# A graph network on one core: three instead of two node tiles fetched by matmul in every second group

### Which function is being tuned?

```python
# block 0 (the first pass over the edges)
x_j = node_features[col]                                          # gather by dst
m = einsum('ei,ej,ijh->eh', x_j, edge_attr_8, W_msg_tp) * norm
m = silu(m) @ W_msg_lin * norm_lin
agg = segment_sum(m, row)                                         # scatter by src
u = silu(einsum('ni,nh,ihk->nk', node_features, agg, W_upd_tp) * norm_upd) @ W_upd_lin * norm_lin
x = layernorm(x + node_features + u)
# block 1: three layers (three more passes over the edges)
for Wn, bn, Wr, b in layers:
    w = relu(edge_attr_16 @ Wn + bn).reshape(E, 16, 16)
    msg = einsum('ei,eio->eo', h[src], w)                         # gather by src
    h = segment_sum(msg, dst) / max(count, 1) + h @ Wr + b        # scatter by dst
x = layernorm(x + h)
```

### What does the change do?

In the groups of buffer 1 (every second group) the matmul fetch takes three tiles, 5 to 7, instead of two; GpSimd gathers five tiles there instead of six. The groups of buffer 0 stay at two and six. All sizes follow from the one constant: a round has five fetched tiles (`SLOTS`) instead of four, so `hi_all`, `lo_all`, the built and stored columns, the masks and the index rows grow by a quarter, and the matmuls of `fetch` and `fetch_x` in a group of buffer 1 have 384 moving columns instead of 256. The places of the selected features in the PSUM tile `cnt` move from column 256 to column 384.

```diff
-FETCH_FROM = (6, 6)
+FETCH_FROM = (6, 5)
 N_FETCH = tuple(G - t for t in FETCH_FROM)
 SLOT = (0, N_FETCH[0])
 SLOTS = sum(N_FETCH)
...
             def copy_x(g, b):
                 act.wait_ge(S["x_selected"], upto(g - GROUPS, 1, 1))
-                nc.scalar.activation(xg[:, b, FETCH_FROM[b] * F:G * F], cnt[:, 256 + b * 2 * F:256 + b * 2 * F + N_FETCH[b] * F],
+                nc.scalar.activation(xg[:, b, FETCH_FROM[b] * F:G * F], cnt[:, 384 + b * 3 * F:384 + b * 3 * F + N_FETCH[b] * F],
                                      ACT.Copy).then_inc(S["x_copied"], 1)
...
                 for t in range(N_FETCH[b]):
-                    at = 256 + b * 2 * F + t * F
+                    at = 384 + b * 3 * F + t * F
                     last = nc.tensor.matmul(cnt[:, at:at + F], x_masked[:, SLOT[b] + t, :], select[:], start=True, stop=True)
```

### Where does the old version spend its time?

How to read it: one execution, slowest core, us unless ns; L and a number is a source line. 1 busy time by engine, 2 the same in 40 slices (tenths; PEclk the granted TensorE clock), 3 DMA queues, 4 the chain that set the end, 5 groups by cost and what they waited for, 6 DMA issues and landing times.

```text
span 3243.3 us, 72750 instructions
## 1 busy us (share of the span) xinstructions
PE 2840.2 (88%) x18946; PEld 2270.9 (70%) x18946; DVE 3025.1 (93%) x5570; ACT 2641.1 (81%) x4446; POOL 2242.7 (69%) x2359
## 2 busy tenths in 40 slices
PE   4888787777799999999988888888888888888887
PEld 3666666666477777777767777777776777777776
DVE  5999999999799999999979999999998999999998
ACT  4888888887488888888868888888887888888886
POOL 4777777775466666666647777777775777777774
PEclk7999999999799999999989999999998999999999
DMA  8544444444122222222222222222222322222221
GB/s 175 132 130 137 134 133 135 133 131 133 35 63 63 63 63 63 63 63 63 61 48 66 64 69 64 68 65 64 69 58 59 69 64 67 66 64 69 64 69 38
DMA packets 262871, 262.26 MB, mean 81 GB/s; under 512 B 60688, under 2 KB 185000, under 8 KB 262580
## 3 DMA queue, kind: packets, MB, share of 16 engines
q1 hardware_dynamic: 186788, 205.93, 21.4%
q0 software_dynamic: 75488, 54.16, 11.4%
q10 hardware_dynamic: 560, 1.81, 0.1%
HBM read 219.50 MB, written 42.15 MB: 81 GB/s over the span
## 4 chain that ended last, share of the span: by engine, by line
DVE 34%; PE 26%; issue 10%; DVEq 3%; ACT 1%; DMA 0%; POOL 0%; ACTq 0%
DVE msg L469 13%; PE acc L905 13%; DVE prod L434 10%; DVE spread L504 5%; PE q L899 4%; PE cnt L860 4%; PE w_ps L847 3%; DVE onehot L488 2%; PE cnt L869 1%; DVE rest L475 1%; ACT parts L718 1%; DVE x_masked L523 1%; DVE q L494 1%; DVEq L431 1%; DVEq L428 0%
## 5 line engine op out<-in xcount | busy, mean ns | idle before, releaser
L305 POOL DMA_INDIRECT xg<-node_table,idx_src x1764 | 1665.7, 944 | 755.2 <-issue 455.3
L905 PE MATMUL acc<-onehot,spread 128*128 128x392 bf16 x9408 | 1648.0, 332 | 92.3 <-DVE spread L504 91.9
L905 PEld LDWEIGHTS acc<-onehot,spread 128*128 128x128 bf16 x9408 | 1338.2, 146 | 340.5 <-DVE spread L504 104.1
L695 ACT ACTIVATE dist<-iota,neg_hi 128x392 bf16<-128x392 f16 x2646 | 1394.0, 607 | 0.0
L702 ACT ACTIVATE onehot<-dist 128x2744 bf16<-128x2744 bf16 (+1 forms) x392 | 944.3, 2409 | 35.2 <-PE acc L905 2.3
L469 DVE TENSOR_REDUCE msg<-prod 128x128 f32<-128x2048 f32 (+1 forms) x392 | 786.4, 2006 | 0.0
L504 DVE TENSOR_TENSOR spread<-q,parts 128x1024 bf16<-128x1024 bf16 x1176 | 736.8, 681 | 0.0
L434 DVE SCALAR_TENSOR_TENSOR prod<-w_ps,xg 128x512 f32<-128x512 f32 x1176 | 726.8, 678 | 4.9 <-DMA xg<-node_table,idx_src 4.7
L305 POOL DMA_INDIRECT yg<-y_table,idx_dst x588 | 574.9, 978 | 212.4 <-issue 176.2
L847 PE MATMUL w_ps<-w_now,ea 112*128 112x256 bf16 x2352 | 348.1, 278 | 163.3 <-DVE prod L434 163.3
L860 PE MATMUL cnt<-cols_now,tab_parts 98*128 98x256 bf16 x3528 | 445.0, 277 | 4.5 <-ACT xg L787 4.5
(11 more groups left out here) (119 smaller groups left out, 1163.1 us busy)
## 6 DMA issues: line engine op xcount, KB each, us to landing
cols_now<-one_hot_columns SPq DMA_DIRECT2D x294, 196.0 KB
ea<-edge_parts SPq DMA_DIRECT2D x294, 192.0 KB
xg<-node_table,idx_src POOLq DMA_INDIRECT x1764
lo_all<-lo_rows SPq DMA_DIRECT2D x394, 64.0 KB
one_hot_columns<-cols_new SPq DMA_DIRECT2D x50, 392.0 KB
hi_all<-hi_rows SPq DMA_DIRECT2D x50, 196.0 KB
yg<-y_table,idx_dst POOLq DMA_INDIRECT x588
edge_parts<-yh SPq DMA_DIRECT2D x147, 64.0 KB
```

The source lines that it names most:

```text
L305: pool.indirect_dma_start(out=to[:, b, t * width:(t + 1) * width], out_offset=None, in_=rows, in_offset=bass.IndirectOffsetOnAxis(ap=idx[w ...
L695: ins = nc.scalar.activation(dist[:, t - first, :], iota[:], ACT.Abs, bias=neg_hi[:, bass.ds(local * G + t, 1)])
L905: last = nc.tensor.matmul(acc[:, 0:HI], columns_of[:, :, t], onehot[:, b, t, :], start=False, stop=end and n == 2 and t == G - 1)
```

### How long did it take before?

| | us |
|---|---|
| median of three runs (lowest to highest) | 3241.32 (3241.16 to 3243.75) |
| the profiled execution, its own time | 3245.51 |
| its span, first to last instruction | 3243.3 |
| PE busy | 2840.2 (88%) |
| DVE busy | 3025.1 (93%) |
| ACT busy | 2641.1 (81%) |
| POOL busy | 2242.7 (69%) |

### What was expected?

Limits taken: GpSimd's gathers, then VectorE with the hi_all load, in the first pass; TensorE in layer 1; VectorE in layers 2 and 3. Terms 10 + 45 + 13 = +68 us gave 3309 us; predicted 3305 us, range 3278 to 3330.

### What happened to the run time?

The edit cost 2.4% of the run time.

The changed kernel takes 3320.22 us (median; 3316.69 to 3327.15) against 3241.24 us (3239.44 to 3243.75) for the kernel before on the same chip: 2.45% slower, a ratio of 1.0245 with a 95% interval of 1.0226 to 1.0263. The prediction was 3305 us, with a range of 3278 to 3330. The profiled execution took 3316.84 us, its span is 3315.0 us, 71.7 us longer than the span before. The medians lie 79.0 us apart: the profiled execution of the changed kernel is one of the two shortest of its four.

A forecast was written before the change was run, and what follows sets the result against it.

The forecast's parts named there:

- TensorE had no room in layer 1: Layer 1, 49 pairs: TensorE busy 700.00 of 700 us, so fetch and selection add 0.91 us per pair, +45 us.
- the selection: Layer 1: the selection grows from 4 to 6 instructions, +0.26 us per pair, beside 0.65 us taken for the fetch.
- Layers 2 and 3: VectorE's mask: 98 pairs: TensorE's gaps take up the matmuls; the longer mask on busy VectorE adds 0.13 us each, +13 us.
- The first pass: the gain was lost where the prediction said: 49 pairs: GpSimd's 1.28 us per pair is lost to VectorE and the hi_all load; +0.2 us per pair, +10 us.
- a cycle of 15.6 us: First pass: VectorE and the hi_all load, each waiting for the other, take some 15.6 us per pair after the change.
- a round of 15.4 us: First pass before the change: GpSimd's 12 gathers, 978 ns each with 0.30 us of issue between, make a pair 15.4 us.
- VectorE's added work: First pass, per pair: column build from 1024 to 1280 elements, about +0.46 us, and mask +0.13 us.
- its wait for the load: First pass: VectorE waits 0.46 us per pair for hi_all; the broadcast grows by a quarter, put at +0.4 us.
- The term left out: the setup: Time ahead of the first scatter: the prediction has no term for it; its sum holds only 10 + 45 + 13 us.
- The rival: First pass gives 30 us back and layer 1 hides half its matmuls: about 3240 us; no chance given, slower "by far the likeliest".
- Its first half: First pass: hi_all load doesn't lengthen, its wait shrinks, VectorE sets 14.75 us per pair, 30 us back; no separate chance given.

### Why was the prediction right in its main mechanisms, and too low in two of its terms?

**The main cause: TensorE had no room in layer 1.** The prediction had TensorE busy in all of layer 1, so that every matmul added there would lengthen it, by 0.91 us in each of 49 pairs of groups, 45 us. Measured: layer 1 with the node update ahead of it went from 863.3 to 908.1 us, +44.8 us, more than half of the span's 71.7. With the count matmuls of layer 1 left out in both kernels, which gives TensorE gaps, the same change cost that layer 5.9 us. In the middle of the layer the period of a pair grew from 16.36 to 17.32 us: 0.64 us by the fetch (2.12 against 1.48 us for twelve matmuls), 0.22 us by the selection (0.74 us for six against 0.52 for four), and 0.10 us by VectorE's longer mask, which holds the selection up (0.84 us for six); with the mask kept at two tiles the period was 17.22 us. The prediction hadn't named that last part, and had put the selection 0.04 us too high. Without the count matmuls the period grew by 0.13 us only, from 15.57 to 15.70 us.

The Trainium skill, in "TensorE: Matmul & The Clock Gate", section "Back-to-back issue gap", gives an isolated matmul of N moving columns N/2.4 + 2.5 ns at full clock, which makes 162.5 ns for 384 columns, and says that at large N this counts too much for matmuls in a stream. The trace of the changed kernel's layer 1, at a granted clock of 1.00, shows the isolated figure in a stream of twelve with a weight load each: from the first of them at 1213.46 us to the next line's start at 1215.41 us are 1.95 us, 162.5 ns each.

**Layers 2 and 3: VectorE's mask.** The prediction had VectorE full there and the matmuls hidden in TensorE's gaps, so that only the mask's 0.13 us would count, 98 times: 13 us. Measured: +13.4 us (1563.7 to 1577.1 us), with the mask at 603 against 471 ns, and VectorE busy 651.74 of 660 us. With the mask at two tiles, all else as changed, the two layers took 1563.2 us.

**The first pass: the gain was lost where the prediction said, and more of it.** It said that dropping one gather of twelve is worth 1.28 us a round to GpSimd, and that VectorE's larger column build and the longer load of hi_all, which wait for each other in a cycle, would take it all back and 10 us more. Measured: +10.8 us in the profiled pair (748.9 to 759.7 us), and +14.8 and +17.8 us in two kernels that have the changed first pass and differ from the changed kernel in the layers only (763.9 against 749.1 us, 766.7 against 748.9 us). With the load issued ahead of the stores, the changed kernel's first pass fell to 720.0 us, 28.9 us under the kernel before; the same edit left the kernel before where it was (748.5 us). GpSimd's relief was real, and the load's place behind six stores is what turned it into a loss. The term was too small: +10 where three traces show 11 to 18. That it came so near has some luck in it, as it is the small difference of two estimates, a cycle of 15.6 us and a round of 15.4 us: VectorE's added work came as forecast (busy 14.08 us a round before and 14.69 after, +0.61), but its wait for the load, forecast to grow by 0.4 to 0.86 us a round, was 0.62 us in the profiled execution and 0.77 and 0.78 us in those two.

**The term left out: the setup.** The prediction gave nothing to the time ahead of the first scatter, though the index rows and the first column builds grow by a quarter too. In the traces it is 51.6, 54.5 and 54.7 us with two tiles and 56.5, 58.6, 59.5 and 60.5 us with three, means of 53.6 and 58.8: about 5 us, and it varies. That the larger rows and builds are its cause wasn't tested. These two terms, some 5 and 4 us, are most of what stands between the prediction's sum, 3309 us, and the measured 3320.22 us; the point forecast, 3305 us, had also been set 4 us under that sum.

**The rival.** The way to the other side, a first pass that gives 30 us back because the load stays short, together with a layer 1 that hides half of its matmuls, did not come about: the load's wait grew from 18.9 to 26.0 us in 650, and layer 1 hid none of its added matmuls. Its first half came true once the load was moved.

**Left open.** Why the changed first pass varies by 7 us between the profiled executions of the three kernels that have it stays open; the wait for hi_all varies with it, 25.3 us in the 640 us from 100 us on where the pass took 759.7 us, 31.7 and 31.8 us where it took 763.9 and 766.7.

### What carries over to other kernels?

One constant can move work in stages whose limits differ; price it stage by stage, with the engine that is full in each, and add. Here the same matmuls cost 0.86 us a pair of groups where TensorE was full and nothing where it had a tenth of its time free. When work is taken from the engine that sets a stage, look at which cycle through another engine and a DMA queue is next, and at how close it stands: a load that waits behind stores it doesn't depend on cost more than the relief brought.

### What did the runs show of the hardware that was not expected?

The granted clock of TensorE in the first pass fell from 0.99 to 0.96 although it had more to do: it stands longer ahead of the fetch, until the column build is done (72.5 us in 640 as against 51.5), and after some of these waits it works at the lower of its two levels. Three such fetches from the timeline of the kernel after:

```profile
412.64 2.53 PE L879 MATMUL w_ps<-cols_new,tab_parts 98*128 98x256 bf16 x12 [1.98 <-DVE cols_new L383]
428.18 1.48 PE L879 MATMUL w_ps<-cols_new,tab_parts 98*128 98x256 bf16 x12 [1.38 <-DVE cols_new L383]
443.89 1.48 PE L879 MATMUL w_ps<-cols_new,tab_parts 98*128 98x256 bf16 x12 [2.08 <-DVE cols_new L383]
```

The same twelve matmuls took 2.53 us once and 1.48 us a round later. The length of the wait alone doesn't decide it: after 2.08 us, the longest of the three, they took 1.48 us too. The kernel before shows the same early in its pass, 2.41 us at 142.03 us after a wait of 2.45 us; its granted clock was 0.97 from 100 to 400 us and 1.00 from 400 to 750 us, where these waits were 1.27 us at most. Nothing here shows that it cost time: from 100 to 740 us VectorE's waits are for hi_all and ScalarE, and no more than 0.4 us of them for TensorE. In the changed kernel with the load of hi_all issued ahead of the stores, where this wait was about 1.16 us in nearly every round, the granted clock was 1.00.

The profile's time for a gather is not the time until its rows are there: the page of the kernel after has 949 ns for a gather of node rows on GpSimd, and 2.3 us from issue to landing. The Trainium skill says so too, in "Perfetto Trace Analysis", section "DMA Instruction — SWDGE (GPSIMD)": the profiled interval ends when the descriptors are made, not when the data has moved. By that rule the trace agrees.
